# A two-layer graph network on one core: gathers written out with direct indices, slots freed in units, work around them moved

**Profiler page.** One profiled execution on the slowest core, in us unless ns is written; L12 is line 12 of the kernel. 1 busy time (PEld: TensorE's weight loads), 2 busy tenths in 40 slices (PEclk: granted clock), 3 DMA queues, 4 the chain that ended last, 5 costly groups with the idle time before them and its releaser, 6 DMA issues.

```text
span 1079.3 us, 18700 instructions
## 1 busy us (share of the span) xinstructions
PE 883.2 (82%) x6120; PEld 800.6 (74%) x6120; DVE 640.3 (59%) x2066; ACT 514.1 (48%) x1270; POOL 620.2 (57%) x632
## 2 busy tenths in 40 slices
PE   0568998998898996769996788789879997999675
PEld 0457797897797795659995588668867986788673
DVE  6468758767876853774544636375546554755231
ACT  6457756755864852526662333334325432532221
POOL 6357777777777776000022777747757674676440
PEclk9989998998998998789998998989989998999895
DMA  9223333333333338000324356526743673476230
GB/s 336 85 69 103 104 104 106 104 101 107 103 104 103 104 103 299 1 25 31 115 98 160 105 180 206 180 78 197 217 137 108 207 224 105 119 216 208 84 88 23
DMA packets 84697, 138.87 MB, mean 129 GB/s; under 512 B 12950, under 2 KB 64256, under 8 KB 84480
## 3 DMA queue, kind: packets, MB, share of 16 engines
q0 software_dynamic: 29952, 81.83, 25.2%
q1 hardware_dynamic: 54240, 55.72, 16.4%
q10 hardware_dynamic: 416, 0.17, 0.1%
HBM read 121.36 MB, written 16.31 MB: 128 GB/s over the span
## 4 chain that ended last, share of the span: by engine, by line
PE 29%; DVE 7%; DMA 6%; ACT 6%; issue 4%; DVEq 3%; POOL 2%; SPq 0%; ACTq 0%; POOLq 0%
PE ps L780 6%; DMA h0t<-message_table 5%; PE ps L716 4%; PE ps L761 4%; PE ps L693 3%; POOL msg L485 2%; PE ps L744 2%; ACT h0t L1056 2%; PE ps L556 2%; DVEq L1315 2%; PE ps L558 2%; ACT mhi L1050 2%; DVE mlo L1558 2%; PE ps L803 1%; PE ps L789 1%
## 5 line engine op out<-in xcount | busy, mean ns | idle before, releaser
L485 POOL DMA_INDIRECT msg<-message_table,st x312 | 310.7, 996 | 184.0 <-issue 139.8
L485 POOL DMA_INDIRECT msg<-ln_table,st x286 | 278.3, 973 | 110.2 <-issue 86.8
L556 PE MATMUL ps<-oh,msg 128*128 128x128 f32 x1248 | 262.7, 293 | 52.4 <-ACT msg L865 24.0
L556 PEld LDWEIGHTS ps<-oh,msg 128*128 128x128 f32 x1248 | 204.9, 198 | 66.4 <-issue 50.3
L558 PE MATMUL ps<-oh,msg 128*128 128x128 f32 x1248 | 248.6, 282 | 0.0
L558 PEld LDWEIGHTS ps<-oh,msg 128*128 128x128 f32 x1248 | 196.8, 199 | 0.0
L885 ACT ACTIVATE oh<-ohb,stw 128x128 f32<-128x128 bf16 x286 | 104.7, 389 | 51.6 <-DVE ohb L1187 51.4
L761 PE MATMUL ps<-sel_t,mhi 128*128 128x256 f32 x400 | 110.9, 309 | 16.1 <-DVE mlo L1558 16.1
L1050 ACT ACTIVATE mhi<-h0t 128x512 fp32r<-128x512 f32 x100 | 63.2, 632 | 118.1 <-PE ps L761 66.7
L1558 DVE TENSOR_TENSOR mlo<-h0t,mhi 128x512 fp32r<-128x512 f32 x100 | 69.1, 691 | 75.5 <-ACT mhi L1050 74.9
L761 PE MATMUL ps<-sel_t,mlo 128*128 128x256 f32 x400 | 101.9, 286 | 0.0
(11 more groups left out here) (162 smaller groups left out, 1771.2 us busy)
## 6 DMA issues: line engine op xcount, KB each, us to landing
h0t<-message_table SPq DMA_DIRECT2D x100, 256.0 KB, 3.7
xh<-in_x SPq DMA_DIRECT2D x10, 640.0 KB, 8.5
message_table<-h SPq DMA_DIRECT2D x8, 640.0 KB, 4.1
msg<-message_table,st POOLq DMA_INDIRECT x312, 3.0
msg<-ln_table,st POOLq DMA_INDIRECT x286, 2.8
layer_out<-xh SPq DMA_DIRECT2D x5, 640.0 KB, 5.6
h0t<-layer_out SPq DMA_DIRECT2D x15, 200.0 KB
out<-h0t SPq DMA_DIRECT2D x15, 200.0 KB
```

Source lines behind the costliest of these rows:

```text
L485: pool.indirect_dma_start(msg[:, h * CH + c, :], None, table, bass.IndirectOffsetOnAxis(ap=st[:, h, row, c:c + 1], axis=0)).then_inc(s_slo ...
L556: pe.matmul(ps[:, h, 0:P], msg[:, k, 0:P], oh[:, k, :], start=(c == 0), stop=(c == CH - 1), skip_group_check=True)
```

**Timings so far.**

| | before |
|---|---|
| median of 3 runs | 1080.36 us |
| profiled execution, its own time | 1081.29 us |
| its span | 1079.3 us |
| granted TensorE clock, mean | 0.929 |
| TensorE matmul busy | 883.2 us (82%) |
| VectorE busy | 640.3 us (59%) |
| ScalarE busy | 514.1 us (48%) |
| GpSimd busy | 620.2 us (57%) |

**Reference program.**

```python
# x 3125 x 256; 53125 edges, sorted by dst
deg = max(segment_sum(1, dst), 1)
h = relu(layernorm(x))
agg = segment_sum(edge_weight[:, None] * h[src], dst)
y = (agg + eps * h) @ w1.T;  h1 = relu(batchnorm(y))
y = (h1 @ w2.T) * deg ** -0.5
x = x + relu(batchnorm(y)) + h
h = relu(layernorm(x))
S = h[src]                                   # layer 1, two relations
msgs = where(rel == r, relu(relu(S @ W[r].T + b[r]) @ W[r].T + b[r]))
agg = segment_sum(msgs, dst)
gates = agg @ W_ih.T + b;  c = sigmoid(i) * tanh(g);  hn = sigmoid(o) * tanh(c)
out = x + mlp3(hn)
```

**Change tried.**

- The two loops of gathers are written out, and each gather takes its row numbers from `ed`; `st`, its copies, and the wait for them go. So do the copies of the weights and of the places.
- TensorE signals after chunks 3, 6 and 9 of a group (`s_used`), and GpSimd waits for these units of slots, for the last unit as before for the whole group's sum.
- In layer 0 the raw rows' normalisation and one-hots of the first half stand ahead of the branch.
- The 13 window bases of a round are loaded one by one in the 15 ticks ahead of the add, no longer all at the add.
- The sum of x and the normalised input moves from VectorE (ticks 296 to 311) to GpSimd behind its layer 0 gathers.
- Four message tiles for three; their loads are issued one tick before the use of the tile that is four back, the MLP's row loads and stores one or two ticks later.
- In layer 1 the builds are 1.5 or 2 ticks apart (2.5 before), begin 6 ticks ahead of their round after the first, and the applies begin at tick 21 of a round (33 before), 1.75 ticks apart (1.42 before); the round is 70 ticks (68), its add at tick 64 of it (69). The last MLP blocks stand 10 ticks apart, the last at tick 313 (318).

```diff
-ROUND = 68
+ROUND = 70
-BUILD_AT = {rd * ROUND + w * 5 // 2: rd * WR + w for rd in range(ROUNDS) for w in range(WR)}
-APPLY_AT = {rd * ROUND + 33 + t * 34 // 24: rd * T + t for rd in range(ROUNDS) for t in range(T)}
+UNITS = ((0, 3), (3, 6), (6, 9), (9, 13))
+BUILD_AT = {w * 3 // 2: w for w in range(WR)}
+BUILD_AT.update({rd * ROUND - 6 + w * 2: rd * WR + w for rd in range(1, ROUNDS) for w in range(WR)})
+APPLY_AT = {rd * ROUND + 21 + t * 42 // 24: rd * T + t for rd in range(ROUNDS) for t in range(T)}
-KEYS_AT.update({rd * ROUND - 20 + 4 * w: rd * WR + w for rd in range(1, ROUNDS) for w in range(2)})
-ADD_AT = {rd * ROUND + ROUND + 1: rd for rd in range(ROUNDS)}
+KEYS_AT.update({rd * ROUND - 16 + 4 * w: rd * WR + w for rd in range(1, ROUNDS) for w in range(2)})
+ADD_AT = {rd * ROUND + 64: rd for rd in range(ROUNDS)}
+BASE_AT = {k - 15 + w: rd * WR + w for k, rd in ADD_AT.items() for w in range(WR)}
-       (8, 248), (9, 274), (14, 285), (15, 296), (10, 307), (11, 318))
+       (8, 248), (9, 273), (14, 283), (15, 293), (10, 303), (11, 313))
...
# GpSimd
+            def slots_free(layer, g, u):
+                if u < len(UNITS) - 1:
+                    wait_alone(pool, s_used, (len(UNITS) - 1) * (layer * GG + g - 2) + u + 1)
+                else:
+                    wait_alone(pool, s_sum[g % 2], layer * TURNS + g // 2)
...
             def gather_runs(layer, table, written):
-                with pool.Fori(1 - layer, TURNS) as i:
-                    for h in range(2):
-                        gathers(h, i + TURNS * layer, table, layer, written)
+                wait_alone(pool, *written)
+                for g in range(0 if layer else 2, GG):
+                    for u, (begin, end) in enumerate(UNITS):
+                        if g >= 2:
+                            slots_free(layer, g, u)
+                        for c in range(begin, end):
+                            k = g % 2 * CH + c
+                            pool.indirect_dma_start(
+                                msg[:, k, :], None, table,
+                                bass.IndirectOffsetOnAxis(ap=ed[:, g, layer, c:c + 1], axis=0)
+                            ).then_inc(s_slot[k], 16)
 
             branch(pool, lambda: gather_all(0, tab, tab_stored), lambda: gather_runs(0, tab, tab_stored))
 
+            pool.wait_ge(s_xr, 16 * NB)
+            for n in range(RUNS):
+                share = xh_flat[:, n * XSHARE:(n + 1) * XSHARE]
+                pool.tensor_tensor(share, share, h0_flat[:, n * XSHARE:(n + 1) * XSHARE], ALU.add).then_inc(s_xh, 1)
...
# TensorE, after a chunk's products
+                if c == CH - 1:
                     last.then_inc(s_sum[h], 1)
+                elif any(c == end - 1 for _, end in UNITS):
+                    last.then_inc(s_used, 1)
...
# VectorE
+            normalise_raw(0)
+            dve.wait_ge(s_sums0, 1)
+            one_hots(0, ed[:, 0, 2, :].bitcast(F32), ew[:, 0, :], 0, True)
             branch(dve, general0, lambda: layer0(True))
...
+                    if k in BASE_AT and ordered:
+                        bases[BASE_AT[k]] = load_base(BASE_AT[k])
                     if k in ADD_AT:
-                        add_round(ADD_AT[k], k // CH - 1, ordered)
+                        add_round(ADD_AT[k], k // CH - 1, ordered, bases)
...
-                        if g + 2 < GG:
-                            indices(g % 2, g + 2, 1)
...
# SyncE
-                if u >= 3:
-                    sp.wait_ge(d_lo, u - 2)
+                if u >= 4:
+                    sp.wait_ge(d_lo, u - 3)
```

More of the change, by code:

```diff
@@ L86 @@
 ADD0 = {AT0 + rd * SPAN0 + SPAN0 - 1: rd for rd in range(ROUNDS)}
+BASE0 = {k - 15 + w: rd * WR + w for k, rd in ADD0.items() for w in range(WR)}
 KEYS0 = {k - 4: q for k, q in BUILD0.items() if q % WR >= 2}
@@ L92 @@
 Z_AT = {tick: q for q, (_, tick) in enumerate(Z)}
-SHARE_AT = {296 + n: n for n in range(RUNS)}
 NW1 = 2 * D
 EVEN = HALF + HALF % 2
+assert min(KEYS_AT) >= -3 and len(KEYS_AT) == len(BUILD_AT) - 2 and len(APPLY_AT) == ROUNDS * T
 assert WR * W <= SC and HALF <= 512 and len(MLP) == RUNS
@@ L210, in build @@
         ew = sb("ew", [P, G, CH])
-        st = sb("st", [P, 2, 3, CH], I32)
-        stw = sb("stw", [P, 2, CH])
+        st = sb("st", [P, 3, CH], I32)
+        stw = sb("stw", [P, CH])
         bi = sb("bi", [P, G], I32)
@@ L300, in build @@
         s_tr, s_h0t = sem("s_tr"), sem("s_h0t")
-        s_st = [sem(f"s_st{h}") for h in range(2)]
+        s_used = sem("s_used")
         h_oh, h_w, h_1 = sem("h_oh"), sem("h_w"), sem("h_1")
@@ L329, in build @@
         e_w, s_xr = sem("e_w"), sem("s_xr")
-        d_mt = [sem(f"d_mt{k}") for k in range(3)]
+        d_mt = [sem(f"d_mt{k}") for k in range(4)]
         g_st, g_oh, g_sum, g_add, g_off = (
@@ L440, in load_messages @@
             def load_messages(u):
-                if u >= 3:
-                    sp.wait_ge(d_lo, u - 2)
+                if u >= 4:
+                    sp.wait_ge(d_lo, u - 3)
                 t = u % T
-                sp.dma_start(mt[:, u % 3, :, :],
-                             mtab.rearrange("(r t p) d -> t p r d", r=2, p=P)[t, :, :, :]).then_inc(d_mt[u % 3], 16)
+                sp.dma_start(mt[:, u % 4, :, :],
+                             mtab.rearrange("(r t p) d -> t p r d", r=2, p=P)[t, :, :, :]).then_inc(d_mt[u % 4], 16)
             sp.wait_ge(s_x1d, 16 * NB)
             sp.wait_ge(s_mtab, TABLE_STORED)
-            for u in range(3):
+            for u in range(4):
                 load_messages(u)
             for k in range(END + 8):
[L453 to L458, removed]
+                if k + 1 in APPLY_AT and APPLY_AT[k + 1] + 4 < ROUNDS * T:
+                    load_messages(APPLY_AT[k + 1] + 4)
+                if k - 2 in MLP_AT:
+                    load_rows(MLP_AT[k - 2])
+                if k - WRITE - 2 in MLP_AT:
+                    store_rows(MLP_AT[k - WRITE - 2])
             sp.wait_ge(ms["st0"], 16 * RUNS + 1)
@@ L538, in _, with products @@
             free_at_first(pe, s_y[0], s_y[1], s_l2a)
[L540 to L545, removed]
-                    last.then_inc(s_sum[h], 1)
[L548 to L558, removed]
+            def products(g, layer, c, first=False):
+                h = g % 2
+                if c == 0:
+                    pe.wait_ge(s_add[h], layer * TURNS + g // 2)
+                last = chunk_products(h, layer, c, layer * 16 * TURNS + g // 2 * 16 + 16, first)
+                if c == CH - 1:
+                    last.then_inc(s_sum[h], 1)
+                elif any(c == end - 1 for _, end in UNITS):
+                    last.then_inc(s_used, 1)
@@ new lines, in chunk_products @@
+            def chunk_products(h, layer, c, landed, first=False):
+                k = h * CH + c
+                pe.wait_ge(s_slot[k], landed)
+                if first:
+                    pe.wait_ge(r_oh, k + 1)
+                    pe.wait_ge(r_norm, k + 1)
+                pe.matmul(ps[:, h, 0:P], msg[:, k, 0:P], oh[:, k, :], start=(c == 0), stop=(c == CH - 1),
+                          skip_group_check=True)
+                last = pe.matmul(ps[:, h, P:2 * P], msg[:, k, P:2 * P], oh[:, k, :], start=False,
+                                 stop=(c == CH - 1), skip_group_check=True)
+                if layer == 0:
+                    last = pe.matmul(ps[:, h, 2 * P:3 * P], ones[:, :], ohb[:, k, :], start=False,
@@ L559, in chunk_products @@
                                      stop=(c == CH - 1), skip_group_check=True)
-                    if layer == 0:
-                        last = pe.matmul(ps[:, h, 2 * P:3 * P], ones[:, :], ohb[:, k, :], start=False,
-                                         stop=(c == CH - 1), skip_group_check=True)
                 return last
@@ L567, in group @@
                     pe.wait_ge(g_oh, t + 1)
-                    chunk_products(0, layer, range(CH), s_slot, t * 16 + 32).then_inc(g_sum, 1)
+                    for c in range(CH):
+                        last = chunk_products(0, layer, c, t * 16 + 32)
+                    last.then_inc(g_sum, 1)
                 windows(pe, layer, group)
@@ L630, in layer0 @@
                             pe.wait_ge(h_w, k - 2 * CH + 1)
-                        products(k // CH % 2, k // CH // 2, 0, [k % CH], k < 2 * CH)
+                        products(k // CH, 0, k % CH, k < 2 * CH)
                     if k == CH - 1 and ordered:
@@ L813, in layer1 @@
                         pe.wait_ge(h_1, k + 1)
-                        products(k // CH % 2, TURNS + k // CH // 2, 1, [k % CH])
+                        products(k // CH, 1, k % CH)
                     if k in BUILD_AT:
@@ L1168, in _ @@
             dve.tensor_scalar(badi[:, :], ps[0:1, 5, 0:1], -2.0 * NPAD, None, ALU.add).then_inc(s_flag, 1)
[L1170 to L1179, removed]
             def hot(m, layer):
                 g, c = divmod(m, CH)
-                if c == 0:
-                    dve.wait_ge(s_st[g % 2], layer * TURNS + g // 2 + 1)
```

(63 more changed lines are left out.)

17 lines of the change are left out of this document (6 added, 11 removed).

**Forecast.** GpSimd's gathers were taken to bound layer 0, with TensorE 93% busy, and TensorE layer 1. The terms gave 1080 - 15 - 20 - 4 = 1041 us; the forecast was 1043 us, between 1018 and 1073.

**Effect.** The edit saved 5.0% of the run time.

| | before | after |
|---|---|---|
| median (4 runs each) | 1080.53 us | 1028.15 us |
| lowest to highest | 1079.31 to 1082.69 | 1023.64 to 1029.14 |
| ratio, 95% interval | | 0.9502, 0.9473 to 0.9531 |
| profiled execution, its own time | 1081.29 us | 1029.14 us |
| span | 1079.3 us | 1027.2 us |

A forecast was written before the change was run, and what follows sets the result against it.

The forecast's parts named there:

- 15 us from layer 0: Layer 0, paced by GpSimd at 1.28 us a gather: earlier gathers gain 15 us; TensorE, 93% busy, could gain about 20 at most.
- 20 from layer 1: Layer 1, paced by TensorE: tiles, spread bases, finer slots and moved builds and applies take half of its 40 us waits.
- 4 from the last MLP block: End of layer 1: the last MLP block five ticks earlier gives perhaps 4 us.
- the share of the slots: Layer 0's first index wait, 22.1 us: slots freed after three chunks start GpSimd about ten ticks earlier, some 12 us.
- the spread bases would overlap with this gain: Layer 0's round changes: bases loaded singly take most of TensorE's 11.4 us wait, overlapping the same 20 us.
- The sum on GpSimd: Behind GpSimd's gathers, where it idles over 100 us: the sum of the input should be hidden.
- The way to a slower kernel: Written-out gathers: code fetch of 0.15 us on each of 598 adds 90 us, ending about 1110 us; chance of slower 0.08.

**Why the prediction was right in its direction and range, and wrong in its parts.**

The main cause of the gain is that VectorE no longer stops at the end of a round of layer 1 to load 13 window bases. In the kernel before it stood about 7.3 us in these loads (0.62 us each) and then added for 4.1 us, so it made no one-hots or keys for 11.4 us. After the first round TensorE waited 8.9 us for a key, the sum of a group came late, and GpSimd stood 11.4 us before it could fill the next slots; over layer 1 it stood 57.7 us. The loads alone, spread over 15 ticks in the kernel before, brought it from 1080.5 to 1050.8 us. Put back alone in the changed kernel, they cost 20.8 us (1048.9 us). With the order of rounds, the slots and the message tiles as before they cost 31 us (1073.9 for 1042.9). The second cause is the fourth message tile with its earlier loads, worth 11.2 us (1042.9 to 1031.7, with the old order and whole halves).

What each part is worth in layer 1 is read from the stretch from its first gather to the end of the span, in the profiled execution of each kernel (us):

| kernel | time | GpSimd's waits in layer 1 | first gather to the end |
|---|---|---|---|
| before | 1080.5 | 57.7 | 495.2 |
| before, bases spread | 1050.8 | 21.7 | 462.7 |
| changed, with old order, whole halves, three tiles, bases at the add | 1073.9 | 52.4 | 488.2 |
| the same, bases spread | 1042.9 | 16.6 | 461.6 |
| the same, and four tiles | 1031.7 | 6.5 | 450.6 |
| changed, halves refilled whole after the add | 1034.6 | 9.9 | 450.9 |
| changed, old order | 1026.6 | 0 | 449.6 |
| changed, bases at the add | 1048.9 | 18.4 | 475.7 |
| changed | 1028.15 | 0 | 450.9 |

Of the 44.3 us that the stretch lost, the bases are 24.8 to 32.5, by what stands around them, and the tiles with their loads 11.0. The written-out gathers and the rest are within 1.1 (462.7 to 461.6), except beside the loads at the add, where they are 7.0 (495.2 to 488.2); the order of the rounds and the slots in units are nothing.

Point by point:

- The forecast was 1043 us, between 1018 and 1073 (its sum gave 1041); it came to 1028.15. The sum expected 15 us from layer 0, 20 from layer 1 and 4 from the last MLP block. In the traces layer 0 gave 12.6 us up to its last gather, and the stretch from layer 1's first gather to the end 44.3.
- **Layer 0, right in size and in what paces it, wrong in the share of the slots.** The forecast said that GpSimd sets the pace, 1.28 us a gather, and that an earlier start of its gathers is gained: some 12 us by the slots in units, perhaps 3 by the raw rows. Its first gather started at 38.7 us for 60.3, then GpSimd stood 10.5 us for the second half's products, and the last gather started 12.6 us earlier. With halves refilled whole after VectorE's add the last started at 418.2 us, so the units of slots are 5 of these 12.6; the other 7.5 go to the direct indices or to the raw rows ahead of the branch, and no run separates them. That the sum came out near is in part luck. The forecast also said that the spread bases would overlap with this gain here. They did: with the bases at the add again the last gather of layer 0 started at 410.9 us, no later, though VectorE stood 29.7 us in the loads. In the kernel before, spreading them did not bring that gather earlier either (427.2 for 425.7).
- **Layer 1, the mis-sized term.** The forecast saw 45 us of GpSimd's waits in the issue idle, took TensorE as the pace, saw it wait 40 us for message tiles, for keys behind an add and for gathered rows, and counted half of these, 20 us. The stretch lost 44.3. From layer 1's first gather to the end both kernels run the same 2798 matmuls: TensorE's idle time there fell from 86.8 to 58.6 us, some 28 less, and its busy time from 408.4 to 392.3, some 16 less, at a mean granted clock of 0.92 and 0.97. So the idle time was counted too small, and the busy time was in no term.
- **GpSimd's waits** went from 57.7 us to none, but layer 1's gathers only from 458.6 to 410.7 us, 47.9 less: its 312 gathers were busy 6.2 us longer (1016 ns in the mean for 996), and 12 gaps of 0.3 us remain where it had stood. Nor is every pause of GpSimd a loss. With the slots refilled whole it stood 9.9 us in the changed kernel, and to the end it took the same 450.9 us.
- **What brought it, half wrong.** The forecast named four tiles, spread bases, finer slots and the moved rounds together. The first two brought it. The moved rounds, the largest edit by its look, are worth nothing: with the old ticks the kernel took 1026.6 us. The tiles show in ScalarE's waits for message tiles, 51.2 us in the kernel before, 56.3 in the changed one with three tiles, old order and whole halves, and 4.0 in the changed one.
- **The last MLP block five ticks earlier, wrong.** 4 us were expected. With all ticks of layer 1 as before, the last block's too, the stretch to the end took 449.6 us for 450.9; no run moves the last block alone. From the last gather to the end took 40.2 us for 36.6. A likely reason is that TensorE has work left over when the last gather is issued: with whole halves, where GpSimd stood 9.9 us, this tail was 31.5 us and the end no later.
- **The sum on GpSimd, not hidden.** The forecast said that it would be, behind the gathers, where GpSimd idles for over 100 us. GpSimd was idle, but its 16 adds ran from 414.1 to 429.9 us, while VectorE still had layer 0's last blocks. One VectorE operation on 128x200 fp32 elements, 255 ns in the median, took 5080 ns and ended when the adds did, and behind it ScalarE stood 8.2 us and TensorE 6.6. The stage to layer 1's first gather was 4.8 us longer than before; with the sum on VectorE again it was 159.5 us for 163.2, and the kernel took 1024.9 us. That is 3 us in the medians, with intervals that overlap, so the loss is shown in the stretch and not in the total. Layer 1's first gather came 6.4 us earlier with it (569.9 us for 576.3), but from there to the end it took 454.1 us for 450.9; why, no run shows. The Trainium skill, "SBUF — State Buffer", "Who interferes with whom", says that GpSimd and VectorE share a pair of ports as an exclusive lock, and that a VectorE `tensor_scalar` in a 2-port mode blocks against GpSimd for the whole instruction. The trace agrees in that the operation stood; but it stood for about five additions of 0.99 us, not for one.
- **The way to a slower kernel did not come.** It was code fetch for gathers that run once each, 0.15 us on each of 598, a price for which no row stood. The gathers' median is 946 ns in both kernels and the gap between them 0.30 us in both. The kernel before could have told it: its 26 gathers of raw rows were already written out and ran once each, at 946 ns and with the same gap of 0.30 us.
- **The clock** was in no term. From layer 1's first gather to the end the granted clock was 0.92 before and 0.97 after (2.4 GHz is 1.00); with the bases spread in the kernel before it was 0.96, and with them put back at the add in the changed kernel 0.94. So it was lower in the kernels in which VectorE stops at the adds. TensorE's 16 us less of busy time for the same matmuls are an estimate of what the clock gave back there; how much of that reached the end no run separates.

The windows view (busy PE, PEld, DVE, ACT, POOL, clock, DMA share, GB/s) of the stretch from layer 1's first gather to the end, kernel before:

```profile
584.10:1079.30 495.20, 408.37 (x2798) 369.36 (x2798) 255.15 (x807) 168.30 (x349) 310.71 (x312) 0.92 0.50 150
```

and of the changed kernel:

```profile
576.30:1027.20 450.90, 392.33 (x2798) 356.82 (x2798) 251.08 (x786) 168.18 (x349) 316.82 (x312) 0.97 0.56 164
```

**What to carry to other kernels.**

Size a change not only by the waits of the busiest engine. Take an engine that could run through a stage without a pause, and its count times its mean cost with the usual gap: here 312 gathers x (0.996 + 0.30) us = 404 us, 54 below the 458.6 that they took. The change brought 47.9 of these, where half of the busiest engine's waits gave 20. It is an upper bound, as pauses of such an engine cost nothing while another still has work (9.9 us did here). A gap marked "issue" of some microseconds on an engine that prepares work for others is worth opening by its source line: here it was 13 register loads in a row, and spreading them over the ticks ahead brought 25 to 32 of the 44 us in layer 1, and none in layer 0. Work moved to an idle GpSimd can hold up VectorE: look for what VectorE has to do in those microseconds. Other VectorE work beside the same additions, a reciprocal of 1.30 us for one, took its usual time.

**What was not expected of the hardware.**

- A load of a register from SBUF by VectorE's sequencer is recorded as 0.30 us, but thirteen in a row come at one per 0.62 us, with VectorE idle all the while.
- One VectorE operation stood behind not one GpSimd addition but the rest of a run of them: 5.08 us, where one addition takes 15.78 / 16 = 0.99 us. It did so in six of the seven kernels with the sum on GpSimd, for 3.9 to 6.7 us; in the seventh it took 0.97 us in the middle of the run. What decides between the two is not known.
- VectorE stood 29.7 us in layer 0 and 26.5 in layer 1 in the changed kernel with the bases at the add. The first cost nothing by the last gather's start; the second made the stretch from layer 1's first gather to the end 24.8 us longer.
- Two GpSimd waits of 9.9 us together cost nothing at the end, as TensorE had work left; the stops of VectorE at the adds of layer 1, some 7 us each, were paid for.
